# First norm and first mixing of a vision tower layer: variances in a compact form spread by DMA, last columns first, each in one block with its recurrence

**Profiler page.** The page is one execution under the profiler, slowest core; times in us unless marked ns, Lnnn a source line. Parts: engine busy times, 40 slices in busy tenths (PEclk is TensorE's granted clock), DMA queues, the critical chain, the costliest instruction groups (busy, mean ns, idle before and its releaser), DMA issues. The chain is left out here.

```text
span 806.3 us, 20734 instructions
## 1 busy us (share of the span) xinstructions
PE 741.0 (92%) x7537; PEld 489.2 (61%) x7537; DVE 442.9 (55%) x680; ACT 523.6 (65%) x971; POOL 244.1 (30%) x268
## 2 busy tenths in 40 slices
PE   4699999999978979999799899999899899799997
PEld 3466666676644669888444398888355423366664
DVE  3599999999987660000299800000488835255555
ACT  2377777777756667666499966666488847544442
POOL 3978888898910000000000000000000057322220
PEclk9699999999999879999899989999899989799999
DMA  3022223321000000000000000000000000001111
GB/s 84 15 79 83 72 66 104 104 73 57 28 2 0 1 0 1 0 0 0 1 2 0 1 0 1 0 0 0 1 1 1 0 1 0 0 27 40 50 43 52
DMA packets 33764, 19.98 MB, mean 25 GB/s; under 512 B 20170, under 2 KB 30008, under 8 KB 33720
## 3 DMA queue, kind: packets, MB, share of 16 engines
q1 hardware_dynamic: 32982, 18.88, 7.7%
q10 hardware_dynamic: 738, 0.51, 0.2%
HBM read 7.84 MB, written 4.19 MB: 15 GB/s over the span
## 5 line engine op out<-in xcount | busy, mean ns | idle before, releaser
L1070 PE MATMUL bank<-big,wt 128*128 (+1 forms) x704 | 139.7, 282 | 5.7 <-DVE ring L1042 5.7
L970 POOL CAST halves<-big 128x512 fp32r<-128x512 f32 x16 | 9.7, 609 | 435.4 <-ACT big L958 435.2
L1103 ACT ACTIVATE big<-bank,dvec 128x128 f32 x256 | 94.0, 367 | 51.0 <-PE bank L1064 42.2
L1070 PEld LDWEIGHTS bank<-big,wt 128*128 128x128 f32 x704 | 110.4, 198 | 7.2 <-DVE ring L1042 7.2
L1064 PE MATMUL bank<-big,wt 128*128 (+1 forms) x504 | 109.0, 298 | 0.6
L1047 DVE TENSOR_TENSOR ring<-big,entry 128x128 f32<-128x128 f32 x4 | 1.2, 293 | 192.0 <-ACT big L1103 191.7
L763 ACT ACTIVATE big<-bank 128x1024 f32<-128x1024 f32 x64 | 65.5, 1024 | 40.6 <-PE bank L594 40.6
L1064 PEld LDWEIGHTS bank<-big,wt 128*128 128x128 f32 x504 | 75.6, 189 | 20.7 <-issue 15.7
L877 PE MATMUL bank<-halves,mean_r 128*128 128x512 f32 x192 | 77.4, 511 | 8.5 <-DVE halves L1246 4.4
L693 DVE TENSOR_REDUCE big<-bank 128x16 f32<-128x1024 f32 x64 | 77.9, 1218 | 9.8 <-PE bank L581 9.6
L581 PE MATMUL bank<-big 32*64 32x256 f32 x1024 | 71.7, 395 | 11.6 <-POOL big L810 7.7
(11 more groups left out here) (147 smaller groups left out, 1307.1 us busy)
## 6 DMA issues: line engine op xcount, KB each, us to landing
big<-big SPq DMA_DIRECT2D x56, 128.0 KB, 2.0
big<-in_x SPq DMA_DIRECT2D x32, 128.0 KB, 2.4
out<-big SPq DMA_DIRECT2D x32, 128.0 KB, 1.7
experts<-in_L_ffn_Wr SPq DMA_DIRECT2D x4, 512.0 KB, 4.0
const<-in_consts ACTq DMA_DIRECT2D x1, 386.0 KB, 3.5
wt<-in_L_tok_qkv_w SPq DMA_DIRECT2D x4, 32.0 KB, 2.5
wt<-in_L_attn_A_W SPq DMA_DIRECT2D x1, 128.0 KB
wt<-in_L_attn_B_W SPq DMA_DIRECT2D x1, 128.0 KB
```

The source lines that it names most:

```text
L1070: pe.matmul(bank[g][par], w_b[g], x, start=True, stop=False)
L1103: act.activation(state_at(k, g), bank[g][par], ACT.Tanh, bias=bias).then_inc(ready[g], 1)
```

**Old kernel.**

| what | us |
|---|---|
| time, median of 3 runs (range) | 803.89 (802.64 to 804.99) |
| the profiled execution: its own time | 808.05 |
| the profiled execution: its span | 806.3 |
| busy in the span: PE / DVE / ACT / POOL | 741.0 / 442.9 / 523.6 / 244.1 |
| DVE busy in 420 to 460 (mixing, 40 us) | 36.56 |
| ACT busy in the same | 37.72 |
| PE busy in the same (matmuls are pipelined) | 38.64 |
| last matmuls of the folding on PE (their line L455), first start to the next matmul | 274.03 to 277.42 |

**Reference program.**

```python
def _layernorm(x, axis=-1, eps=1e-05):
    m = jnp.mean(x, axis=axis, keepdims=True)
    v = jnp.var(x, axis=axis, keepdims=True)
    return (x - m) / jnp.sqrt(v + eps)
...
h = _L0_tok_ref(x, ...)                      # (4, 4096, 64)
h = h + _L0_attn_ref(_layernorm(h), ...)     # first norm, then this:
    x = einsum('bsi,hi->bsh', x, in_W) + in_b            # 64 -> 128 features
    for l in range(2):
        bx = einsum('bsh,gh->bsg', x, B_W[l]) + B_b[l]
        dx = einsum('bsh,gh->bsg', x, D_W[l]) + D_b[l]
        h_t = tanh(h_(t-1) @ A_W[l].T + bx_t)            # along s, all h_t kept as hs
        y = einsum('bsh,gh->bsg', hs, C_W[l]) + C_b[l] + dx   # the mixing
        x = layernorm(x + y) * ln_w[l] + ln_b[l]
    return einsum('bsh,oh->bso', x, out_W) + out_b
h = h + _L0_ffn_ref(_layernorm(h), ...)
```

**Patch.** The variance is computed in a compact form. For each 32 columns of the square one matmul of 32 output partitions, with a weight matrix that is zero but for one column (two in the norm) of 1/128 (1/64), adds the sum to one row of a PSUM region of 128 partitions by 32 (norm: 64 for two tiles) elements. Ln and Exp run on that region alone. The result is stored to DRAM and loaded from there by DMA to all the partitions that need it, and a multiplication in SBUF scales the data, on GpSimd in the norm, on VectorE in the mixing. VectorE now copies the centred tile (or y plus bias) from PSUM to SBUF, and ScalarE squares it there. Tiles are taken in the order 10 to 15, 0 to 9, and the recurrence stands in the same block: its warm-up waits for the scaling of the first six tiles, its main pass for all. The first mixing writes over the states it read, so the two large buffers swap roles in the second layer.

```diff
--- before.py
+++ after.py
+C_PICK64, C_PICK128 = C_COSQ + 256, C_COSQ + 320
...
+    c[0:64, C_PICK64 + 30] = 1.0 / 64
+    c[64:128, C_PICK64 + 34] = 1.0 / 64
+    c[:, C_PICK128 + 31] = 1.0 / 128
...
+        m.spread_in = nc.dram_tensor("spread_in", (TILES // 2, 2, 4, 8 * CHUNKS // 2), F32, kind="Internal").ap()
+        m.spread_mix = nc.dram_tensor("spread_mix", (COLS // 4, 4, 4 * CHUNKS), F32, kind="Internal").ap()
...
-        norm_states(m, "in")
-        for layer in range(LAYERS):
-            recurrence(m, layer)
-            mix_and_norm(m, layer)
-        norm_states(m, "ffn")
+        first_layer(m)
+        second_layer(m)
+        last_mix(m)
+        second_norm(m)
...
-        self.even, self.odd = m.bank[6], m.bank[7]
+        self.even, self.odd = m.bank[0], m.bank[2]
...
+            last.then_inc(self.done, 1)
...
+def first_layer(m):
+    m.u = m.big1[:, CHUNKS * COLS - BROWS * COLS:].rearrange("p (c n) -> p c n", n=BROWS)
+    N = FirstNorm(m)
+    R = Recurrence(m, 0, m.u, m.wide2)
+    R.inputs, R.read, R.folded = N.scaled, (N.log, N.GROUPS), N.folding.done
+    with m.nc.Block() as block:
+        @block.tensor
+        def _(pe):
+            N.tensor(pe)
+            R.tensor(pe)
+        @block.scalar
+        def _(act):
+            N.scalar(act)
+            R.scalar(act)
+        @block.gpsimd
+        def _(pool):
+            N.gpsimd(pool)
+        @block.sync
+        def _(sp):
+            N.sync(sp)
+        @block.vector
+        def _(dve):
+            R.clear(dve)
+            N.vector(dve)
+            prepare_experts(m, dve)
+            R.compare(dve)
+    R.again()
...
+def second_layer(m):
...
+    R.inputs, R.read, R.folded = X.scaled, (X.log, X.PAIRS), None
...
+WARM_TILE = (COLS - WARM) // 4
+COL_ORDER = list(range(WARM_TILE, COLS // 4)) + list(range(WARM_TILE))
+class FirstNorm:
...
+        self.b_c, self.b_v = m.bank[4:8], (m.bank[1], m.bank[3])
+        self.square = m.big2[:, 0:3 * NT].rearrange("p (n c) -> p n c", c=NT)
+        self.inverse = m.wt[:, W_Q:W_PROJ + 1, :].rearrange("p n c -> p (n c)")
+        self.wide = m.big2[:, TILES * NT:]
+        self.u = m.u[:, :, :].rearrange("p c r -> p (c r)")
+    def at(self, i):
+        return slice(NT * COL_ORDER[i], NT * COL_ORDER[i] + NT)
+    def tensor(self, pe):
+        m = self.m
+        h = m.h[:, :, :].rearrange("p c r -> p (c r)")
+        for s in range(-2, TILES):
+            if within(s + 2, TILES):
+                at_least(pe, self.evicted, s - 1)
+                pe.matmul(self.b_c[(s + 2) % 4][:, :], m.const[:, C_CENT64:C_CENT64 + 128], h[:, self.at(s + 2)],
+                          start=True, stop=True).then_inc(self.centred, 1)
+            if within(s, TILES):
+                at_least(pe, self.squared, s + 1)
+                at_least(pe, self.log, s // 2 - 1)
+                bank, par = self.b_v[s // 2 % 2], s % 2
+                for j in range(4):
+                    for c in range(4):
+                        last = pe.matmul(bank[32 * c:32 * c + 32, 32 * par:32 * par + 32],
+                                         m.const[:, C_PICK64 + 30 - j:C_PICK64 + 62 - j],
+                                         self.square[:, s % 3, 32 * (4 * c + j):32 * (4 * c + j) + 32],
+                                         start=(j == 0), stop=(j == 3))
+                last.then_inc(self.variance, 1)
+                self.folding.multiply(pe, s)
+    def invert(self, act, g):
+        inverse = self.inverse[:, 64 * g:64 * g + 64]
+        act.wait_ge(self.variance, 2 * g + 2)
+        act.activation(inverse, self.b_v[g % 2][:, 0:64], self.m.ACT.Ln, bias=self.m.eps[:, :]).then_inc(self.log, 1)
+        act.wait_ge(self.log, g + 1)
+        act.activation(inverse, inverse, self.m.ACT.Exp, scale=-0.5).then_inc(self.rstd, 1)
+    def scalar(self, act):
+        act.preload_act_table_set("natural_log_exp_and_others")
+        for i in range(TILES):
+            act.wait_ge(self.evicted, i + 1)
+            at_least(act, self.variance, i - 2)
+            act.activation(self.square[:, i % 3, :], self.u[:, self.at(i)], self.m.ACT.Square).then_inc(self.squared, 1)
+            if i % 2 == 1 and i > 1:
+                self.invert(act, i // 2 - 1)
+        self.invert(act, self.GROUPS - 1)
+    def sync(self, sp):
+        for g in range(self.GROUPS):
+            rows = self.m.spread_in[g]
+            start = NT * COL_ORDER[2 * g]
+            sp.wait_ge(self.rstd, g + 1)
+            sp.dma_start(rows.rearrange("a c (r n) -> (c r) a n", n=32),
+                         self.inverse[:, 64 * g:64 * g + 64].rearrange("r (a n) -> r a n", a=2)).then_inc(self.sent, 16)
+            sp.wait_ge(self.sent, 16 * (g + 1))
+            at_least(sp, self.scaled, 2 * (g - 3))
+            for p in range(HALF):
+                sp.dma_start(self.wide[64 * p:64 * p + 64, start:start + 2 * NT].rearrange("q (a c x) -> q a c x", a=2, c=4),
+                             rows[:, :, 128 * p:128 * p + 128].partition_broadcast(64)).then_inc(self.spread[g % 4], 16)
+    def vector(self, dve):
+        for s in range(-2, TILES):
+            if within(s + 2, TILES):
+                dve.wait_ge(self.centred, s + 3)
+                dve.tensor_copy(self.u[:, self.at(s + 2)], self.b_c[(s + 2) % 4][:, :]).then_inc(self.evicted, 1)
+            self.folding.keep(dve, s)
+    def gpsimd(self, pool):
+        for i in range(TILES):
+            g = i // 2
+            pool.wait_ge(self.spread[g % 4], 32 * (g // 4 + 1))
+            pool.wait_ge(self.squared, i + 1)
+            pool.tensor_tensor(self.u[:, self.at(i)], self.u[:, self.at(i)], self.wide[:, self.at(i)], self.m.ALU.mult)\
+                .then_inc(self.scaled, 1)
+class FirstMix:
...
+    def tensor(self, pe):
+        m = self.m
+        rows = lambda p: slice(BROWS * p, BROWS * p + BROWS)
+        half = lambda p: slice(64 * p, 64 * p + 64)
+        for s in range(-1, self.PAIRS):
+            if within(s + 1, self.PAIRS):
+                at_least(pe, self.evicted, HALF * s)
+                y = self.b_y[HALF * ((s + 1) % 2):HALF * ((s + 1) % 2) + HALF]
+                for p in range(HALF):
+                    pe.matmul(y[p][:, :], m.wt[half(p), W_D0, :], m.u[half(p), self.cols(s + 1), :], start=True, stop=False)
+                for p in range(HALF):
+                    pe.matmul(y[p][:, :], m.wt[:, W_C0, :], m.wide2[:, self.cols(s + 1), rows(p)], start=False, stop=True)\
+                        .then_inc(self.mixed, 1)
+            if within(s, self.PAIRS):
+                at_least(pe, self.squared, s + 1)
+                at_least(pe, self.log, s - 1)
+                for j in range(8):
+                    for c in range(self.CPT):
+                        at = CHUNKS * c + 32 * j
+                        last = pe.matmul(self.b_v[s % 2][32 * c:32 * c + 32, 0:32],
+                                         m.const[:, C_PICK128 + 31 - j:C_PICK128 + 63 - j],
+                                         self.square[s % 2][:, at:at + 32], start=(j == 0), stop=(j == 7))
+                last.then_inc(self.variance, 1)
+    def scalar(self, act):
+        ACT = self.m.ACT
+        act.preload_act_table_set("natural_log_exp_and_others")
+        for s in range(-1, self.PAIRS):
+            if within(s + 1, self.PAIRS):
+                act.wait_ge(self.evicted, HALF * (s + 2))
+                at_least(act, self.variance, s)
+                act.activation(self.square[(s + 1) % 2], self.pair(s + 1), ACT.Square).then_inc(self.squared, 1)
+            if within(s, self.PAIRS):
+                inverse = self.inverse[:, 32 * s:32 * s + 32]
+                act.wait_ge(self.variance, s + 1)
+                act.activation(inverse, self.b_v[s % 2][:, 0:32], ACT.Ln, bias=self.m.eps[:, :]).then_inc(self.log, 1)
+                act.wait_ge(self.log, s + 1)
+                act.activation(inverse, inverse, ACT.Exp, scale=-0.5).then_inc(self.rstd, 1)
+    def sync(self, sp):
+        for s in range(self.PAIRS):
+            rows = self.m.spread_mix[s]
+            sp.wait_ge(self.rstd, s + 1)
+            sp.dma_start(rows.rearrange("c (r n) -> (c r) n", n=32), self.inverse[:, 32 * s:32 * s + 32]).then_inc(self.sent, 16)
+            sp.wait_ge(self.sent, 16 * (s + 1))
+            at_least(sp, self.scaled, s - 3)
+            sp.dma_start(self.wide[s % 4].rearrange("q (c x) -> q c x", x=CHUNKS),
+                         rows[:, 0:CHUNKS].partition_broadcast(128)).then_inc(self.spread[s % 4], 16)
+    def vector(self, dve):
+        by_col = lambda v: v.rearrange("p (c r) -> p c r", r=BROWS)
+        for s in range(self.PAIRS + self.LAG):
+            if within(s, self.PAIRS):
+                for p in range(HALF):
+                    dve.wait_ge(self.mixed, HALF * s + p + 1)
+                    dve.tensor_scalar(self.m.wide2[:, self.cols(s), BROWS * p:BROWS * p + BROWS],
```

(156 more changed lines are left out.)

174 lines of the change are left out of this document (136 added, 38 removed).

**Predicted.** The prediction took TensorE as the limit after the change; 803.9 less 9 us in the first mixing and 7 in the first norm gave 788 us, range 780 to 797, with 0.90 for faster by over 0.3%.

**Effect.** Run time went up by 1.2%.

The changed kernel takes 812.61 us (median of 4 runs, 810.34 to 818.03) against 803.82 us (median of 4, 802.64 to 804.99). The ratio is 1.0124, with a 95% interval from 1.0078 to 1.017: slower by 1.2%. The two traces thus differ by 2.3 us only and the medians by 8.8; the traces tell which stage gained and which lost, the medians how much.

The account below looks back on a forecast made before the run.

Parts of the forecast that it names:

- Scaling, the spread by DMA and its latency run beside the 24 warm-up steps.: Recurrence warm-up: scaling and DMA spread overlap it; block's end, last scaling and barrier shrink to about 2 us.
- The change leaves TensorE as the limit: First mixing: with splits and wide Ln and Exp gone, TensorE sets the pace at 3.7 us a step.
- its two terms: Mixing step on TensorE: W_D and W_C products 2.5 us, plus 32 narrow variance matmuls 1.2 us.
- The mixing in 63 us, saving 9: First mixing matmul to next recurrence's first W_A matmul: 16 steps 59 us, 61 with slow start, about 2 for the end; 72.2 before.
- The norm in 37 us, saving 7: First centring matmul to first W_A matmul: 25 us for 16 tiles, about 9 folding, 3 start and end; 43.8 before.
- The sum, 788: Whole kernel: 803.9 less 9 in the mixing and 7 in the norm gives 788 us.
- The named way to be slower: Narrow, unrolled matmuls cost twice as much, 2.4 us a mixing step and 1.3 a tile; chance of slower 0.06.
- its 817: Kernel time in us if narrow matmuls cost twice as much: 13 us over.
- Less idle time should also keep the clock up at the recurrence's start: Start of the recurrence: less idle time keeps the clock up; nothing counted for it.

Follow-up runs that it names:

- both obstacles taken away: Changed kernel with stores on ScalarE's queue and the mixing's loads from distinct addresses of the input: 788.0 us against 804.48 of before, ratio 0.979.

**Why the prediction was wrong.**

The main cause: the change made the first mixing wait for its DMA. At each of the 16 steps a load spreads 4 KB of statistics to 128 partitions, 512 KB in all, in pieces of 1 KB, and from one small place in DRAM these came at about 106 GB/s: 5.0 us from issue to landing and 5.18 us a step, where TensorE needs 3.66 and the old mixing took 3.90. The stretch from the first mixing matmul to the next recurrence grew from 72.2 to 78.7 us. With half of the load it took 62.8 us and the kernel 799.7. With as many bytes read from 512 KB of distinct addresses of the input, in pieces of 4 KB, the load landed in 3.5 us, the stretch took 65.7 us and the kernel 799.8; with all partitions reading the same 4 KB of that same input, in pieces of 1 KB, the load took 5.0 us again and the kernel 810.4. That the load sets the pace is shown. Why it is slow is shown in part: a load of the same size from distinct addresses in pieces of only 512 B, elsewhere in the kernel, landed in 4.2 us and moved up to 350 GB/s, so the shared place counts, and what the size of the pieces adds was not measured.

The second cause: in the norm each store to DRAM stood behind the loads of the pair of tiles before it on SyncE's queue, 6.75 us a pair. So the last tile was scaled at 310 us, and the recurrence, which had started 32.9 us after the first centring matmul (43.8 before), stood for 7.6 us before its main pass. From its first W_A matmul to the mixing it took 110.7 us instead of 102.2: behind the wait TensorE also ran at its lower clock level (1.2 GHz) for nearly 6 us, where a row of two records took 0.63 us instead of 0.39. With the stores issued from ScalarE's queue in both stages this wait was gone, that stretch took 101.5 us and the kernel 802.4 us (0.9961 of before, 0.9931 to 0.9991), while the mixing kept its 78.5 us.

Point by point:

- "Scaling, the spread by DMA and its latency run beside the 24 warm-up steps." This is the step that failed. It put the DMA down as a latency at the end, of the last tiles only, and never as a rate: 512 KB every 3.7 us is about 143 GB/s. The runs showed 106 GB/s in its place, and a step of 5.18 us. It also overlooked that VectorE's scaling of an early step stands in program order ahead of the copies of a later one, and passes a late load on to ScalarE and TensorE at once. No row named beneath the prediction had a DMA in it.
- "The change leaves TensorE as the limit", 3.7 us a mixing step. As a statement on the engine it was right: the first steps took 3.66 us. That the number fits is luck, since its two terms were both off and cancelled: the W_D and W_C products take 401.52 - 398.55 = 2.97 us (2.5 forecast from a step in which the next matmuls were of another type), the narrow variance matmuls 402.21 - 401.52 = 0.69 us (1.2 forecast, from matmuls of the attention that have 64 columns, where these have 32).
- The mixing in 63 us, saving 9. With both obstacles taken away it took 62.6 us. Where the loads shared one place it took 78.7.
- The norm in 37 us, saving 7. It took 32.9, a saving of 10.9: the narrow matmuls of a tile cost 0.39 us instead of the 0.65 forecast, 4 us over 16 tiles. The recurrence behind it gave back 8.5, of which 7.6 are the wait before the main pass. With the norm alone as in the change the kernel took 802.0 us, 0.9965 of before (0.9938 to 0.9993).
- The sum, 788. The kernel with stores on ScalarE's queue and loads from distinct addresses took 788.0 us (785.6 to 789.3). So what parted the forecast from the result is the price of the DMA, in two forms. That the sum is met to the digit is luck in part: in that trace the norm took 34.4 us (37 forecast), the second recurrence 103.2 (102.0 before, no change forecast) and what follows it 236.2 (238.3 before).
- The named way to be slower, narrow matmuls at twice their price, didn't happen; they cost 0.6 of what was forecast. That its 817 lies nearer to the measured 812.6 than the forecast does says nothing for it.
- "Less idle time should also keep the clock up at the recurrence's start", counted as nothing. It did: the first rows of the recurrence took 0.39 us where they took 0.63 before. It was worth little: without the wait the stretch took 101.5 us against 102.2. And the new wait took the clock down later on.

The Trainium skill, DMA: Bandwidth & Descriptors, section "Anatomy of one DMA — SWDGE (gpsimd) path", fits a DMA's time as 2.0 us plus its bytes at 436 GB/s; for 512 KB that is an estimate of 3.2 us by that page. The traces agree nearly for distinct addresses in pieces of 4 KB (3.3 to 3.5 us, on SyncE's queue and not GpSimd's), and differ for distinct addresses in pieces of 512 B (4.0 to 4.3 us) and most for one place read by all partitions in pieces of 1 KB (5.0 us), where the measurement decides.

What stays open. The second recurrence took 1.3 us more in the trace of after (103.3 against 102.0 us), and also 103.2 us with both obstacles away. With the old mixing it took 101.9, so it comes with the new one; whether by the swapped buffers or by the last scalings beside it, no run tells. How much of the slow load is the shared place and how much its 1 KB pieces is open too. The norm with its recurrence, the mixing and the second recurrence make 5.4 us more in the two traces (-2.4 + 6.5 + 1.3). The medians differ by 8.8 us and the two traces by 2.3; the trace of before is of an execution 4.2 us above its median, that of after of the fastest of its four, and the four runs of after spread over 7.7 us. What the slower executions of after lose, and where, no trace shows.

**What to carry to other kernels.**

When a change replaces wide arithmetic by a broadcast through DRAM, price the broadcast as a rate: bytes written to SBUF per step over the time of the step, and compare it with a rate that this kind of load has been seen to reach; here many partitions reading the same few KB in pieces of 1 KB got 106 GB/s where distinct addresses in pieces of 4 KB got 144. When a run swaps the source of a load, compare the numbers and sizes of the packets too: a source that lies in one piece for each partition makes larger ones, and then two things have changed. Don't queue a small store, on which the next load depends, behind the big load of the step before. And an instruction that waits for a DMA passes its wait on to all that stands behind it on its engine, also to work that doesn't need the data.

**What the runs showed of the hardware.**

- A load of 512 KB to 128 partitions landed in 5.0 us when all read the same 4 KB in pieces of 1 KB, in 4.0 to 4.3 us from distinct addresses in pieces of 512 B, and in 3.5 us (3.3 with the stores on the other queue) from distinct addresses in pieces of 4 KB. The fastest slices of 0.3 us in the windows shown moved 198, 350 and 423 GB/s. It made no difference whether the small place was a scratch tensor written just before or the input.
- Four places instead of one, each read by 32 partitions with a load of its own, gave 111 GB/s (16 KB apart, with a larger store) and 109 GB/s (1 MB apart) over the stage, no more than one place; in single slices the latter reached 290 GB/s.
- Two loads from one place under way at once took 6.3 us each, and the stage as long as with one at a time (78.5 against 78.7 us).
- A store of 32 KB issued behind loads on the same queue landed in 5.1 us, from the other queue in 4.0 us; one of 16 KB in 4.7 and 3.3 us.
- 32 matmuls with 32 output partitions each and 32 columns, over the four groups of output partitions in turn, took 0.69 us, 22 ns each.
- After PE had stood for 7.6 us the granted clock was 0.53 for 6 us and then 1.00 again.
